# Quantised MLP stage: one unrolled program in groups of four tiles, with the element-wise work dealt out anew

**Profile.** One profiled execution on the slowest core, in us unless ns is written; L12 is line 12 of the kernel. 1 busy time (PEld: TensorE's weight loads), 2 busy tenths in 40 slices (PEclk: granted clock), 3 DMA queues, 4 the chain that ended last, 5 costly groups with the idle time before them and its releaser, 6 DMA issues. The chain is left out here.

```text
span 2879.8 us, 34821 instructions
## 1 busy us (share of the span) xinstructions
PE 2444.1 (85%) x11795; PEld 1383.2 (48%) x11795; DVE 2272.1 (79%) x3112; ACT 1853.0 (64%) x2597; POOL 842.5 (29%) x470
## 2 busy tenths in 40 slices
PE   6899999997899999999999999996345666556997
PEld 3476666663344444444444444442134665354775
DVE  5687777764999999999999999994669998465454
ACT  5465555545788998889888888984334554213443
POOL 0122111101444444444444444441001000301554
PEclk9999999999899999999999999998556676656999
DMA  1000000001000000000000000000000010200211
GB/s 68 12 19 16 18 15 15 15 2 80 0 1 37 0 0 37 0 37 0 37 0 37 0 37 0 0 1 11 0 21 30 29 36 8 92 26 24 76 67 38
DMA packets 26069, 68.09 MB, mean 24 GB/s; under 512 B 3192, under 2 KB 15288, under 8 KB 24632
## 3 DMA queue, kind: packets, MB, share of 16 engines
q1 hardware_dynamic: 25632, 64.13, 6.5%
q10 hardware_dynamic: 288, 2.10, 0.2%
HBM read 60.91 MB, written 5.31 MB: 23 GB/s over the span
## 5 line engine op out<-in xcount | busy, mean ns | idle before, releaser
L251 PE MATMUL a_ps<-a_x,a_w 128*128 128x512 f32 x1536 | 695.4, 597 | 25.3 <-DVE a_kf L599 12.6
L251 PEld LDWEIGHTS a_ps<-a_x,a_w 128*128 128x128 f32 x1536 | 291.5, 191 | 404.6 <-issue 368.0
L774 POOL TENSOR_TENSOR a_den<-a_qf,a_ksum 128x1024 f32<-128x1024 f32 x128 | 271.0, 2117 | 510.7 <-DVE a_qf L592 474.1
L777 POOL TENSOR_TENSOR a_num<-a_qf,a_kvsum 128x1024 f32<-128x1024 f32 x128 | 294.8, 2303 | 186.1 <-DVE a_kvsum L617 186.0
L2425 DVE TENSOR_REDUCE x_rn<-x_sqk 128x8 f32<-128x512 f32 x256 | 174.3, 681 | 106.1 <-ACT x_sqk L2349 102.0
L2349 ACT ACTIVATE x_sqk<-x_b_k 128x512 f32<-128x512 f32 x256 | 152.9, 597 | 157.3 <-PE x_b_k L2261 151.0
L262 PE MATMUL a_ps<-a_att,a_w 128*128 128x512 f32 x480 | 215.8, 592 | 0.0
L592 DVE SCALAR_TENSOR_TENSOR a_qf<-a_eq,a_qf 128x1024 f32<-128x1024 f32 x128 | 195.3, 1526 | 1.7
L2242 POOL TENSOR_TENSOR x_kn<-x_craw,x_w 128x256 f32<-128x256 f32 x64 | 47.0, 734 | 503.3 <-DVE x_craw L2414 481.7
L445 ACT ACTIVATE a_den<-a_den,consts 128x1024 f32<-128x1024 f32 x128 | 147.0, 1148 | 55.8 <-POOL a_den L774 55.8
L599 DVE SCALAR_TENSOR_TENSOR a_kf<-a_ek,a_ps 128x1024 f32<-128x1024 f32 x128 | 155.5, 1215 | 28.2 <-ACT a_ps L441 20.9
(11 more groups left out here) (398 smaller groups left out, 5344.1 us busy)
## 6 DMA issues: line engine op xcount, KB each, us to landing
a_w<-layers SPq DMA_DIRECT2D x8, 2577.0 KB, 9.4
x_craw<-ctx SPq DMA_DIRECT2D x32, 256.0 KB, 2.7
y_cx<-ctx_t SPq DMA_DIRECT2D x16, 512.0 KB, 3.6
m_wb<-m_scratch SPq DMA_DIRECT2D x16, 512.0 KB, 3.8
m_w<-experts SPq DMA_DIRECT2D x8, 544.0 KB, 4.8
x_w<-xattn_w ACTq DMA_DIRECT2D x1, 1536.0 KB, 9.2
x_all<-x_t SPq DMA_DIRECT2D x4, 256.0 KB, 9.3
t_scratch<-t_q_t SPq DMA_DIRECT2D x4, 256.0 KB, 3.7
```

Source lines behind the costliest of these rows:

```text
L251: last = nc.tensor.matmul(bank(tile, j), col(par, part * HK + u * P, P), x[:, t0:t0 + BANK], start=True, stop=True)
L774: nc.gpsimd.tensor_tensor(by_batch(den[:, b, :]), by_batch(qf[:, b, :]), bcast(ksum[:, b, :], S), ALU.mult).then_inc(d_ready, 1)
L777: nc.gpsimd.tensor_tensor(by_batch(num[:, b, :]), by_batch(qf[:, b, :]), bcast(kvsum[:, b, :], S), ALU.mult).then_inc(n_ready, 1)
```

**Old kernel.**

| | us |
|---|---|
| median of three runs | 2884.91 |
| the profiled execution's own time | 2881.91 |
| its span, first to last instruction | 2879.8 |
| VectorE busy over the whole span | 2272.1 (79%) |
| TensorE matmul busy over the whole span | 2444.1 (85%) |
| ScalarE busy over the whole span | 1853.0 (64%) |
| the MLP stage: from its first layer-norm instruction to the first one of the next stage | 1993.97 to 2114.23 |

**Reference program.**

```python
def _L0_ffn_ref(x, w_gate, w_up, w_down):          # 128 -> 512 -> 128
    def _weight_quant(w):
        scale = 1.0 / jnp.clip(jnp.mean(jnp.abs(w)), 1e-05)
        return jnp.clip(jnp.round(w * scale), -1.0, 1.0) / scale
    def _act_quant(x):
        scale = 127.0 / jnp.clip(jnp.max(jnp.abs(x), axis=-1, keepdims=True), 1e-05)
        return jnp.clip(jnp.round(x * scale), -128.0, 127.0) / scale
    def _bitlinear(x, w):
        return jnp.einsum('bsi,oi->bso', _act_quant(x), _weight_quant(w))
    gate = jax.nn.silu(_bitlinear(x, w_gate))
    up = _bitlinear(x, w_up)
    return _bitlinear(gate * up, w_down)
...
x = x + _L0_ffn_ref(_layernorm(x, axis=-1), L0_ffn_w_gate, L0_ffn_w_up, L0_ffn_w_down)
```

**Modification.** The layer norm, the quantising and the loops become one block without loops, over four parts of 512 tokens (four tiles each). In the layer norm the squares go from GpSimd to ScalarE. For the weights ScalarE forms the product with the scale and VectorE rounds and clips in two operations. Scales of the inputs and of the hidden rows are worked out for four tiles at a time. In the hidden layer VectorE rounds and clips in two operations, ScalarE takes the rounding constant off again, and ScalarE instead of VectorE scales the output. Each engine's order is written out: TensorE and ScalarE take the first two tiles of the next group ahead of the current group's second half, and the other two inside it; the transposes back and the addition follow each group. All of the old blocks in the listing above goes. What comes in their place, with the declarations, the mean and variance matmuls left out:

```diff
...
+        ps = ctx.enter_context(nc.psum_tensor("f_ps", [P, 8 * BANK], F32))
+        parts, per = 4, TILES // 4
...
...
+                def turn_x(p):
+                    pe.wait_ge(normed, p + 1)
+                    for t in range(per):
+                        last = nc.tensor.transpose(bank(4 + p)[:, t * P:(t + 1) * P], xn[:, (per * p + t) * P:(per * p + t + 1) * P], ident)
+                    last.then_inc(x_turned, 1)
+
+                def turn_back(p):
+                    pe.wait_ge(x_quant, p + 1)
+                    for t in range(per):
+                        last = nc.tensor.transpose(half_bank(4 + p)[:, t * P:(t + 1) * P], xq[:, p % 2, t * P:(t + 1) * P], identb[:, :])
+                    last.then_inc(xq_turned, 1)
+
+                def gate_up(t):
+                    pe.wait_ge(xq_kept, t // per + 1)
+                    wait_past(pe, h_ready, t - 1)
+                    b = 2 * (t % 2)
+                    for i in range(2):
+                        last = nc.tensor.matmul(bank(b + i), xqt[:, t * P:(t + 1) * P], wt[:, i, :], start=True, stop=True)
+                    last.then_inc(gu_ready, 1)
+
+                def turn_h(t):
+                    pe.wait_ge(h_quant, t + 1)
+                    wait_past(pe, h_kept, t)
+                    for c in range(FCH):
+                        last = nc.tensor.transpose(half_bank(4)[:, c * P:(c + 1) * P], hq[:, t % 2, c * P:(c + 1) * P], identb[:, :])
+                    last.then_inc(h_turned, 1)
+
+                def down(t):
+                    pe.wait_ge(h_kept, t + 1)
+                    wait_past(pe, y_set, t - 1)
+                    for c in range(FCH):
+                        last = nc.tensor.matmul(bank(6 + t % 2)[:, 0:P], hqt[:, t % 2, c * P:(c + 1) * P],
+                                                wt[:, 2, c * P:(c + 1) * P], start=(c == 0), stop=(c == FCH - 1))
+                    last.then_inc(down_done, 1)
+
+                def turn_y(p):
+                    pe.wait_ge(y_set, per * (p + 1))
+                    wait_past(pe, x_out, p)
+                    for t in range(per):
+                        last = nc.tensor.transpose(bank(5)[:, t * P:(t + 1) * P], y[:, (per * p + t) % (2 * per), :], ident)
+                    last.then_inc(y_turned, 1)
+
+                for p in range(parts):
+                    mean(p)
+                for p in range(parts):
+                    var(p)
+                    if p == 2:
+                        pe.wait_ge(w_summed, 1)
+                        pe.wait_ge(centred, 1)
+                        nc.tensor.matmul(bank(0)[:, 0:3], ones, wsum[:, :], start=True, stop=True).then_inc(w_mean, 1)
+                turn_x(0)
+                turn_x(1)
+                turn_x(2)
+                turn_x(3)
+                pe.wait_ge(ident_set, 1)
+                turn_back(0)
+                pe.wait_ge(w_set, 1)
+                gate_up(0)
+                gate_up(1)
+                for p in range(1, parts):
+                    turn_back(p)
+                for p in range(parts):
+                    t = per * p
+                    if p == 0:
+                        gate_up(2)
+                        gate_up(3)
+                    if p + 1 < parts:
+                        gate_up(t + 4)
+                        gate_up(t + 5)
+                    if p == 0:
+                        pe.wait_ge(xq_kept, 4)
+                    turn_h(t)
+                    turn_h(t + 1)
+                    down(t)
+                    turn_h(t + 2)
+                    down(t + 1)
+                    turn_h(t + 3)
+                    down(t + 2)
+                    if p + 1 < parts:
+                        gate_up(t + 6)
+                    down(t + 3)
+                    if p + 1 < parts:
+                        gate_up(t + 7)
+                    turn_y(p)
             @block.scalar
             def _(act):
+                def keep_x(p):
+                    act.wait_ge(xq_turned, p + 1)
+                    nc.scalar.activation(xqt[:, of(p)], half_bank(4 + p), ACT.Copy).then_inc(xq_kept, 1)
+
+                def silu(t):
+                    act.wait_ge(gu_ready, t + 1)
+                    act.wait_ge(backs_set, t // per + 1)
+                    wait_past(act, h_ready, t - 1)
+                    nc.scalar.activation(gate[:, t % 2, :], bank(2 * (t % 2)), ACT.Silu, scale=gback[:, t:t + 1]).then_inc(gated, 1)
+
+                def to_integer(t):
+                    act.wait_ge(h_clipped, t + 1)
+                    wait_past(act, h_turned, t - 1)
+                    nc.scalar.activation(hq[:, t % 2, :], hr[:, t % per, :], ACT.Identity, bias=unround[:, 0:1]).then_inc(h_quant, 1)
+
+                def keep_h(t):
+                    act.wait_ge(h_turned, t + 1)
+                    wait_past(act, down_done, t - 1)
+                    nc.scalar.activation(hqt[:, t % 2, :], half_bank(4), ACT.Copy).then_inc(h_kept, 1)
+
+                def scale_y(t):
+                    act.wait_ge(down_done, t + 1)
+                    wait_past(act, y_turned, t // per - 1)
+                    nc.scalar.activation(y[:, t % (2 * per), :], bank(6 + t % 2)[:, 0:P], ACT.Copy, scale=hback[:, t:t + 1]).then_inc(y_set, 1)
+
+                nc.scalar.preload_act_table_set(LOG_EXP)
+                for p in range(parts):
+                    act.wait_ge(centred, p + 1)
+                    nc.scalar.activation(tmp[:, of(p)], xn[:, of(p)], ACT.Square).then_inc(squared, 1)
+                for p in range(parts):
+                    act.wait_ge(var_ready, p + 1)
+                    nc.scalar.activation(tmp[:, of(p)], bank(4 + p), ACT.Ln, bias=eps5).then_inc(logged, 1)
+                    act.wait_ge(logged, p + 1)
+                    nc.scalar.activation(tmp[:, of(p)], tmp[:, of(p)], ACT.Exp, scale=-0.5).then_inc(rstd_ready, 1)
+                act.wait_ge(w_scaled, 2)
+                for i in range(3):
+                    nc.scalar.activation(wr[:, i, :], wf[:, i, :], ACT.Copy, scale=wscale[:, i:i + 1]).then_inc(w_product, 1)
+                act.wait_ge(cleared, 1)
+                keep_x(0)
+                silu(0)
+                silu(1)
+                for p in range(1, parts):
+                    keep_x(p)
+                for p in range(parts):
+                    t = per * p
+                    if p == 0:
+                        silu(2)
+                        silu(3)
+                    if p + 1 < parts:
+                        silu(t + 4)
+                        silu(t + 5)
+                    to_integer(t)
+                    to_integer(t + 1)
+                    keep_h(t)
+                    to_integer(t + 2)
+                    keep_h(t + 1)
+                    scale_y(t)
+                    to_integer(t + 3)
+                    keep_h(t + 2)
+                    scale_y(t + 1)
+                    if p + 1 < parts:
+                        silu(t + 6)
+                    keep_h(t + 3)
+                    scale_y(t + 2)
+                    if p + 1 < parts:
+                        silu(t + 7)
+                    scale_y(t + 3)
...
+                def centre(p):
+                    dve.wait_ge(mean_ready, p + 1)
+                    nc.vector.tensor_tensor(xn[:, of(p)], x_in[:, of(p)], bank(p), ALU.subtract).then_inc(centred, 1)
+
+                def normalise(p):
+                    dve.wait_ge(rstd_ready, p + 1)
+                    nc.vector.tensor_tensor(xn[:, of(p)], xn[:, of(p)], tmp[:, of(p)], ALU.mult).then_inc(normed, 1)
+
+                def some(ap, p):
+                    return ap[:, per * p:per * (p + 1)]
+
+                def scales(p, most, scale, back):
+                    c.done(nc.vector.tensor_scalar(some(most, p), some(most, p), 1e-5, None, ALU.max))
+                    c.done(nc.vector.reciprocal(some(scale, p), some(most, p)))
+                    c.done(nc.vector.tensor_scalar(some(scale, p), some(scale, p), 127.0, None, ALU.mult))
+                    c.done(nc.vector.reciprocal(some(back, p), some(scale, p)))
+
+                def quantise_x(p):
+                    turned = tiles_of(bank(4 + p))
+                    dve.wait_ge(x_turned, p + 1)
+                    c.done(nc.vector.tensor_reduce(some(xmax, p), turned, AX_X, ALU.max, apply_absolute_value=True))
+                    scales(p, xmax, xscale, xback)
+                    c.done(nc.vector.tensor_tensor(tiles_of(xr[:, p % 2, :]), turned, bcast(some(xscale, p), P), ALU.mult))
+                    c.done(nc.vector.tensor_scalar(xr[:, p % 2, :], xr[:, p % 2, :], ROUND, -ROUND, ALU.add, ALU.add))
+                    wait_past(dve, xq_turned, p - 1)
+                    nc.vector.tensor_scalar(xq[:, p % 2, :], xr[:, p % 2, :], 127.0, -128.0, ALU.min, ALU.max).then_inc(x_quant, 1)
+                    dve.wait_ge(w_scaled, 3)
+                    nc.vector.tensor_scalar(some(gback, p), some(xback, p), wback[:, 0:1], None, ALU.mult).then_inc(chain, 1)
```

(181 more changed lines are left out.)

**Forecast.** No engine fills the 120.26 us stage; hand-overs inside two-tile loops bound it. VectorE's 66 us plus allowances of 6, 9, 7 and 10 give 98 us, 22 less, so the kernel takes 2863 us, range 2853 to 2872.

**After the run.** The edit saved 1.2% of the run time.

The kernel takes 2849.53 us (median of four runs, 2847.27 to 2852.13) against 2883.29 us before: the ratio is 0.9884, with a 95% interval of 0.9867 to 0.9901, or 33.8 us less. The profiled execution took 2847.27 us, its span is 2845.5 us.

The account below looks back on a forecast made before the run.

Parts of the forecast that it names:

- the table loads: First loop: ScalarE loads an activation table on each of eight turns, 10.3 us in all; VectorE works 22.26 of 36.42 us.
- the wait for the down matmul: Second loop: VectorE works 26.35 of 42.85 us, and 14.2 us of its idle time ends with the down matmul.
- working two tiles at a time: Both loops of the 120.26 us stage: hand-overs inside loops that work on two tiles at a time bound it.
- VectorE's work: Whole stage: 71.92 us falls to 66 us after work moves to ScalarE or is folded away and smaller work is added.
- gaps between dependent operations: Changed stage: an estimated allowance of 6 us on top of VectorE's work.
- waits in the layer norm: Layer norm of the changed stage: an estimated allowance of 9 us.
- drain after the last group, with the barrier: End of the changed stage: an estimated 7 us; the end now takes 6.98 us, for all tiles.
- waits where one group of four tiles follows another: Three group changes: Silu queues behind the previous group's transposes and copies; VectorE waits 3 to 4 us each, 10 allowed.
- the six more rounds of scales and the smaller operations: Work added to VectorE: six rounds at about 1.1 us each, some 6.5, and about 1.5 us for smaller operations.
- reaches the end whole: After the stage: barriers separate all stages, so the stage's full 22 us saving shows in the kernel's time.
- The way to a slower kernel: In-order queues make VectorE, ScalarE and some 20 us of start and drain follow each other: kernel 2889 us; slower, chance 0.02.
- VectorE to set the pace of the unrolled program: Changed stage: once unrolled, VectorE is the engine that sets the pace, with 66 us of work.

**Why the prediction was right and wrong.**

**The main cause.** VectorE's queue lost two waits. With the output scaling alone moved from VectorE to ScalarE the stage fell by 17.7 us, since VectorE no longer waited for the down matmul (14.2 us before); with the Silu loop alone written out, so that its table is loaded once and not eight times, by 10.3; with both, and nothing else of the change, by 27.8 (120.26 to 92.48 us). The whole change took 30.8 us from the stage. In the kernel's time the two edits took 25.4 us of 33.8. The rest of the change nets 3.0 us in the stage: ahead of the hidden layer it is 5.3 us shorter than with the two edits alone, and from there on 2.3 us longer, with VectorE waiting 9.5 us where one group of four tiles follows another. Less work on VectorE isn't the main part: moving the scaling removed 5.6 us of its work and 17.7 us of time.

**Right: direction and bottleneck.** The prediction read the stage as bound by hand-overs inside the loops, with the table loads and the wait for the down matmul as the two items, and the measurements bear out both. It also put the blame on working two tiles at a time; that was not needed, since the two edits kept the order by two tiles (one of them only wrote a loop out) and still took 27.8 us. What counted was the order in VectorE's queue: the rounding of the next two tiles stood behind two scalings that waited 1.27 and 0.52 us for the matmul's round trip. The Trainium skill, "PSUM — Partial Sum Buffer", section "Engine vs sequencer instructions", says that the queues of ScalarE, VectorE and GpSimd are strict FIFO. The traces agree: with the scalings out of VectorE's queue the second loop went from 42.85 to 25.11 us.

**Wrong: the size.** The forecast was a stage of 98 us and a kernel of 2863 us; measured were 89.49 and 2849.53 us, below the range's lower end of 2853. The first step that failed is the sum for the stage: VectorE's work after the change plus allowances, most of them estimated without a row, for "what isn't covered". Every term was set too high, so the errors all pointed one way; the gaps, the work and the layer norm make up 7.2 of the 8.5 us:

| term of the sum | forecast, us | measured, us |
|---|---|---|
| VectorE's work | 66 | 63.8 |
| gaps between dependent operations | 6 | about 3 |
| waits in the layer norm | 9 | 6.8 (3.8 for the mean, 3.0 for the deviation) |
| drain after the last group, with the barrier | 7 | 6.2 (5.3 and 0.9) |
| waits where one group of four tiles follows another | 10 | 9.5 |
| stage | 98 | 89.5 |

The gaps are what is left of 89.49 when work (63.77), named waits (21.6) and the barrier (0.9) are taken off. In the work, the six more rounds of scales and the smaller operations were put at 8.0 us; the operations on the scales took 8.3 us after and 2.4 before, so 5.9 more. The term that came from reading the order of the queues, 3 to 4 us at each of three group changes, was the good one (3.5, 3.0 and 3.0); the allowances for gaps and layer norm, which had no row behind them, were not.

**Wrong: the range.** Taken from the earlier median of 2884.91 us, the stage's 30.8 us alone would have given 2854.1 us, just inside. The median of before was 1.6 us lower in the comparison (2883.29), and the kernel gained 3.0 us more than the stage. Here a second step failed: the forecast said that the saving "reaches the end whole" and left no room for what follows. From this stage's end to the end of the kernel seven profiles spread over 7 us (762.5 to 769.7), and the profile of after happens to be the shortest; its 3.0 us stand in the next stage, under a higher granted clock over its first 30 us (0.78 against 0.67). With the two edits alone it went the other way: 27.8 us in the stage, 25.4 in the kernel. Whether part of the 3.0 us is lasting stays open.

**The way to a slower kernel** (the in-order queues lock the engines, stage 124 us) did not come about. Queues in order do cost: with each group started only after the one before it, the stage took 96.20 us, 6.7 more. That is the size of the overlap, far from the sum of all engines' work.

**Who sets the pace now.** The forecast took VectorE to set the pace of the unrolled program; this is half right. A third rounding operation put back on VectorE added 6.84 us of work and 3.50 us of time to the loop part; the waits for ScalarE's Silu and for the last transposes took up the rest.

**What to carry to other kernels.**

Before regrouping a pipeline, look in the busiest engine's queue for an operation that waits for the end of a round trip through other engines, and move that one operation to the engine at the end of the trip: here this alone took 17.7 us off the stage, for 16 operations of 0.35 us. (Putting it later in the same queue was not tried.) Look for an activation-table load with the count of a loop's turns; writing out that one loop on that one engine took 10.3 us off. Together the two gave 27.8 of the 30.8 us of a full regrouping. And when a forecast sums allowances, take each from a row, since setting every one of them too high moved the sum by 8.5 us.

**What the runs showed of the hardware.**

A loop that holds only one kind of activation still loaded its table on every turn: eight loads of 1283 ns for eight turns, one when the loop was written out. The Trainium skill, "ScalarE activation tables: per-element evaluation and per-set limits", section "Table sets in the compiler and the runtime", says that the loads are placed per block; the count here agrees with that. The Trainium skill, "ScalarE: Activation LUTs", section "What ACT_TABLE_LOAD costs", gives about 1283 ns for a load and about 1380 ns for a drain with it at every switch to a different set. The 1283 ns agree. A drain on top doesn't show here, with ScalarE idle before the load: Silu started 1.29 to 1.30 us after the load's start, and each load removed gave back 1.24 us. Only the first of the eight loads came after other work with another table.

Work added to the engine that looked like the pace-setter cost half its length, since that engine's own waits shrank by the other half (2.9 us at the group changes, 0.9 us at the end).
